# First attention layer: VectorE's work redistributed between the four counting steps of a period, and Q's rope over two periods

### Which function is being tuned?

```python
q = (h @ Wq.T).reshape(B, S, 32, 32).transpose(0, 2, 1, 3)
k, v = (h @ Wk.T), (h @ Wv.T)          # 8 heads each, repeated 4 times
qr, kr = apply_rope(q, cos, sin), apply_rope(k, cos, sin)
draft = einsum('bhqd,bhkd->bhqk', qr, kr) + causal
_, keep = top_k(draft, 128)
scores = draft / sqrt(32) + mask(keep)  # min outside keep and in the future
out = (softmax(scores) @ v) ... @ Wo.T
x = x + out
```

### What was edited?

VectorE's `nearest` is split into its three passes (`turn`, `mask`, `top`), and they are spread over the counts: part of them stands behind `first_step` and `next_step(K, 1)` instead of ahead of them, and the first two `turn` stand ahead of the next period's `first_threshold`. Q's rope moves from the end of period 1 to the middle of period 2, K's from the end of period 2 to the middle of period 3, and the low halves of both go behind `choose` in period 3. TensorE's wait for the free product bank (`pv_free`) goes behind the third block of scores. The projections are made at one place of the period, one each in periods 0 and 1, two in period 2, V's transposition in period 3. GpSimd's lists follow (Q's high halves at the end of period 2, K's in period 3 ahead of the deviation).

```diff
-            return [[("p", it, 0), ("p", it, 1)], [("p", it, 2), ("p", it, 3)], [("v", it)], []][K % 4]
+            return [[("p", it, 0)], [("p", it, 1)], [("p", it, 2), ("p", it, 3)], [("v", it)]][K % 4]
...
                 by_keys(1)
-                pe.wait_ge(a["pv_free"], K)
                 for n, (j, i, kt) in enumerate(todo):
-                    if n == 3:
-                        between(0)
                     if n == 6:
-                        between(1)
+                        between()
                     pe.wait_ge(a["st_free"], AT_ST["b", K, j, i, kt] + 1)
                     if n + 2 < len(todo):
                         by_keys(n + 2)
+                    if n == 0:
+                        pe.wait_ge(a["pv_free"], K)
...
+                    def between():
+                        if more:
+                            make(more[0])
+                        if K0 <= K - 1 < K1:
                             flag(K - 1)
-                        if n == 1 and K + 1 < K1:
+                        if K + 1 < K1:
                             if (K + 1) % 4 == 0:
                                 stacked((K + 1) // 4)
                             scores(K + 1)
+                        if len(more) > 1:
+                            make(more[1])
...
-                        if k < len(more):
-                            made(more[k])
+                        if k == (2, 3)[K % 4 < 2] and more:
+                            made(more[0])
...
+                    if len(more) > 1:
+                        made(more[1])
                     if K + 1 < K1:
                         maxima(K + 1)
...
                 for K in range(K0, K1):
-                    if K > K0:
-                        nearest(K - 1, 0)
+                    held, more = K > K0, (K // 4 + 1) % NG
+                    if held:
+                        turn(K - 1, 2, 4)
+                        mask(K - 1, 0, 4)
+                        top(K - 1, 0, 2)
                     first_step(K)
+                    if held:
+                        top(K - 1, 2, 4)
                     if K - 3 >= K0:
                         finalize(K - 3)
-                    if K > K0:
-                        nearest(K - 1, 1)
+                    if held:
+                        turn(K - 1, 4, 8)
+                        mask(K - 1, 4, 8)
+                    if K % 4 >= 2 and more:
+                        rope(K // 4 + 1, K % 4 - 2)
                     next_step(K, 1)
-                    if K > K0:
+                    if held:
+                        top(K - 1, 4, 8)
                         choose(K - 1)
+                    if K % 4 == 3 and more:
+                        low_halves(K // 4 + 1, 0)
+                        low_halves(K // 4 + 1, 1)
                     next_step(K, 2)
...
                     sides(K)
+                    turn(K, 0, 2)
                     if K + 1 < K1:
                         first_threshold(K + 1)
-                    if K % 4 in (1, 2) and (K // 4 + 1) % NG:
-                        rope(K // 4 + 1, K % 4 - 1)
...
                 for K in range(4 * NG * b, 4 * NG * (b + 1)):
+                    more = K // 4 % NG + 1 < NG
+                    if K % 4 == 3 and more:
+                        stack_high(K // 4 + 1, 1)
                     if not last_of_batch(K):
                         deviation(K + 1)
-                    if K % 4 in (1, 2) and K // 4 % NG + 1 < NG:
-                        stack_high(K // 4 + 1, K % 4 - 1)
+                    if K % 4 == 2 and more:
+                        stack_high(K // 4 + 1, 0)
```

More of the change, by code:

```diff
@@ L505, in between @@
                             scores(K + 1)
-                    if more:
-                        make(more[0])
+                        if len(more) > 1:
+                            make(more[1])
                     if K - 2 >= K0:
@@ L650, in rope, with low_halves @@
                 dve.wait_ge(a["roped"][m], it + 1)
+            def low_halves(it, m):
+                x, sh = ((a_NX, a_SH), (a_KX, a_KSH))[m]
                 if it >= 2:
@@ L737, in sides, with turn, mask @@
                 step(dve.tensor_tensor(a_L[:, 0:w, 0], t, sigma, ALU.mult))
[L739 to L743, removed]
+            def turn(K, x0, x1):
+                for x, (j, i, h) in list(enumerate(columns(K)))[x0:x1]:
                     where, n = span_of(K, j, h)
                     ch.mark(dve.tensor_scalar(a_D[:, where], a_S[:, K % 2, where], a_sigma[:, K % 2, x:x + 1], None, ALU.mult))
+            def mask(K, x0, x1):
                 ch.reached(dve)
-                for x, (j, i, h) in own:
+                for x, (j, i, h) in list(enumerate(columns(K)))[x0:x1]:
                     where, n = span_of(K, j, h)
@@ L750, in nearest, with top @@
                                                      in1=a_D[:, where], op0=ALU.is_ge, op1=ALU.subtract, reverse1=True))
+            def top(K, x0, x1):
                 ch.reached(dve)
-                for x, (j, i, h) in own:
+                for x, (j, i, h) in list(enumerate(columns(K)))[x0:x1]:
                     ch.mark(dve.max(a_L[:, x, 1:9], a_D[:, span_of(K, j, h)[0]]))
@@ L821, in aatt_vector @@
                     rope(b * NG, m)
+                    low_halves(b * NG, m)
                 scores_out(K0)
@@ L842, in aatt_vector @@
                     sides(K)
+                    turn(K, 0, 2)
                     if K + 1 < K1:
                         first_threshold(K + 1)
-                    if K % 4 in (1, 2) and (K // 4 + 1) % NG:
-                        rope(K // 4 + 1, K % 4 - 1)
                 K = K1 - 1
                 finalize(K - 2)
-                nearest(K, 0)
-                nearest(K, 1)
+                turn(K, 2, 8)
+                mask(K, 0, 8)
+                top(K, 0, 8)
                 choose(K)
@@ L871, in build @@
             for K in range(4 * NG * bb, 4 * NG * (bb + 1)):
+                more = K // 4 % NG + 1 < NG
+                if K % 4 == 3 and more:
+                    POOL_LIST += [("high", K // 4 + 1, 1, n) for n in range(2 * HG)]
                 POOL_LIST += [("sd", K + 1)] if not last_of_batch(K) else []
-                if K % 4 in (1, 2) and K // 4 % NG + 1 < NG:
-                    POOL_LIST += [("high", K // 4 + 1, K % 4 - 1, n) for n in range(2 * HG)]
+                if K % 4 == 2 and more:
+                    POOL_LIST += [("high", K // 4 + 1, 0, n) for n in range(2 * HG)]
         POOL_AT = {key: n for n, key in enumerate(POOL_LIST)}
```

### What did one profiled run look like?

The page is one execution under the profiler, slowest core; times in us unless marked ns, Lnnn a source line. Parts: engine busy times, 40 slices in busy tenths (PEclk is TensorE's granted clock), DMA queues, the critical chain, the costliest instruction groups (busy, mean ns, idle before and its releaser), DMA issues. The chain is left out here.

```text
span 6606.2 us, 78135 instructions
## 1 busy us (share of the span) xinstructions
PE 4554.1 (69%) x29040; PEld 2621.5 (40%) x29040; DVE 4092.0 (62%) x9147; ACT 2507.4 (38%) x5615; POOL 989.7 (15%) x713
## 2 busy tenths in 40 slices
PE   5504556555585555665555769679998989998698
PEld 3302333333333333333333335356554455563354
DVE  5888777787725877778878221466675367663212
ACT  3514556555613555565556110113333023332000
POOL 1101111011001111101110000053342134430000
PEclk8655666666587666666666889779999989999899
DMA  1000000000021000000000220200002200002301
GB/s 50 3 1 8 8 8 3 9 8 3 26 80 43 3 8 9 8 4 9 8 3 10 92 90 0 86 28 18 26 21 69 80 23 22 26 15 86 106 0 51
DMA packets 120561, 190.41 MB, mean 29 GB/s; under 512 B 28594, under 2 KB 78386, under 8 KB 120180
## 3 DMA queue, kind: packets, MB, share of 16 engines
q1 hardware_dynamic: 120180, 185.50, 8.2%
HBM read 135.13 MB, written 50.33 MB: 28 GB/s over the span
## 5 line engine op out<-in xcount | busy, mean ns | idle before, releaser
L580 ACT ACTIVATE junk<-a_arena 128x1024 bf16<-128x1024 f32 (+6 forms) x1792 | 1457.5, 816 | 200.0 <-DVE a_arena L727 121.7
L444 PE MATMUL bank<-QS,KS 97*128 97x512 f32 x576 | 380.6, 661 | 956.0 <-DVE a_arena L808 738.8
L402 PE MATMUL bank<-KS,QS 96*128 96x512 f32 (+2 forms) x704 | 380.8, 628 | 516.6 <-DVE a_arena L667 246.6
L588 ACT ACTIVATE a_arena<-bank 128x512 f32<-128x512 f32 x576 | 321.7, 592 | 952.4 <-PE bank L449 930.3
L1432 DVE TENSOR_REDUCE b_arena<-bank 128x1 f32<-128x512 f32 (+3 forms) x768 | 408.2, 556 | 318.2 <-PE bank L1123 181.4
L444 PEld LDWEIGHTS bank<-QS,KS 97*128 97x128 f32 x576 | 143.0, 248 | 1094.7 <-DVE a_arena L808 749.0
L1319 ACT ACTIVATE b_arena<-bank 128x512 f32<-128x512 f32 (+3 forms) x768 | 339.9, 491 | 513.4 <-PE bank L1151 266.9
L902 POOL TENSOR_TENSOR a_arena<-a_arena,halves 128x4 f32<-128x4 f32 (+1 forms) x64 | 96.6, 1510 | 2780.9 <-DVE a_arena L685 2780.9
L1670 PE MATMUL bank<-arena 128*128 128x512 f32 x1024 | 487.8, 599 | 25.2 <-ACT arena L1734 25.2
L1512 POOL CAST QK_B<-b_arena 32x1024 fp32r<-32x1024 f32 x256 | 418.1, 1633 | 556.7 <-DVE b_arena L1415 523.6
L667 DVE TENSOR_SCALAR_CACHE_REDUCE a_arena<-bank 128x1024 f32<-128x1024 f32 (+6 forms) x448 | 358.5, 823 | 118.2 <-PE bank L403 74.2
(11 more groups left out here) (237 smaller groups left out, 9016.7 us busy)
## 6 DMA issues: line engine op xcount, KB each, us to landing
b_arena<-in_b_w SPq DMA_DIRECT2D x48, 512.0 KB, 3.5
a_arena<-n_L_attn_a_hidden_states SPq DMA_DIRECT2D x32, 512.0 KB, 3.5
arena<-x SPq DMA_DIRECT2D x32, 512.0 KB, 13.3
b_arena<-x SPq DMA_DIRECT2D x32, 512.0 KB, 4.4
a_arena<-in_a_wq SPq DMA_DIRECT2D x16, 512.0 KB, 3.8
ot<-a_arena SPq DMA_DIRECT2D x128, 64.0 KB, 1.7
a_arena<-in_a_wo SPq DMA_DIRECT2D x16, 512.0 KB, 6.9
a_arena<-ot SPq DMA_DIRECT2D x16, 512.0 KB, 7.3
```

Of the source, the lines that this page charges most:

```text
L402: pe.matmul(dst[:, c:c + w], q, keys[:, c:c + w], start=True, stop=(c + w < n))
L444: pe.matmul(dst.rearrange("p (h n) -> p h n", h=HG), a_KS[0:97, par, kt * P:kt * P + P], a_QS[0:97, par, :, i * P:i * P + P], start=True, ...
L580: act.activation(a_junk[:, m % 2, 0:n], a_S[:, K % 2, where], ACT.Sign, bias=a_t[:, K % 2, k, x:x + 1], scale=-1.0, accum_out=a_acc[:, K % ...
L588: act.activation(a_PT[:, n, :], st_slot(key), ACT.Exp, scale=EXP_SCALE).then_inc(a["st_free"], 1)
```

### What were the times without the change?

| what | value |
|---|---|
| median of 3 runs | 6610.71 us (6605.14 to 6611.06) |
| the profiled execution's own time | 6608.16 us |
| its span in the profile | 6606.2 us, TensorE's mean granted clock 0.777 |
| TensorE, VectorE, ScalarE, GpSimd busy | 69%, 62%, 38%, 15% of the span |
| first attention layer, VectorE between 300 and 1000 us | 574.91 us busy of 700 |
| the same stretch, TensorE and ScalarE | 306.74 and 309.77 us busy |
| VectorE's wait ahead of a step for a count (L702), whole span | 434.8 us |
| TensorE's wait for `finalize` (L444, released by L808) | 738.8 us |

### What was expected?

VectorE sets the first attention layer's pace. Four periods fall from 199.5 to 180.5 us, 19 a group; 16 groups give 304, about 290 as a batch's last group has no rope: 6610.7 - 290, about 6320 us, range 6215 to 6430.

### Did it help?

The kernel now needs 4.4% less time.

The changed kernel takes 6315.34 us (median of 4 runs, 6314.79 to 6318.19) against 6609.8 us for the kernel before, measured with it: the ratio is 0.9557, with a 95% interval of 0.9540 to 0.9573, so 294.5 us less. The profiled execution took 6314.88 us.

What follows compares the result with a forecast made beforehand.

Steps and rivals of the forecast that it cites:

- the place of TensorE's wait for the product bank: Period 1: the bank wait delays ScalarE's second count and VectorE idles 8.03 us; moving it helps save 7 us.
- Q's rope: Period 2: rope and low halves, about 13 us, delay work overlapping counts; halves leave, rope fills waits: 62.8 to about 47.
- period 1: Second count follows the first step by its own order, first step waits less: 49.5 to 42.5 us, 7 less.
- its rival, a slower kernel: First layer: each period waits 6 us behind projections and halves, period 2 keeps its length; about 6650 us; slower, chance 0.07.
- period 3: Takes halves, second projection delays maxima before first count; gives back about 4 us of waits and K's old halves' place: 51.
- the 40.2 us of period 0: Period 0 of a head group in the first attention layer: taken as 40.2 us before, to stay near 40.
- the two large maxima in period 1: Period 1: first step no longer waits for two of the four large maxima; included in the 7 us less.

### Why was the prediction right in its total, and which of its steps missed?

The total: 6320 us was predicted and 6315.3 us measured, 294.5 us less than before. The main cause is the one that the prediction named first, the place of TensorE's wait for the product bank. But the steps behind the total held only in part: the cause pays in other periods than the one named, the rope's move saved little, periods 1 and 3 missed in size or reason, one number was read from the wrong group, and one term was not named. That these misses came to almost nothing together is luck.

The main cause held. The prediction said that ScalarE's second count (each period searches its thresholds by four counts on ScalarE, which VectorE waits for) started late because the third exponential stands ahead of it in ScalarE's order, and that exponential's scores stood behind TensorE's wait for the product bank, which VectorE frees in `finalize`. The kernel before shows it in period 1, first VectorE's new threshold for the second count, then ScalarE:

```profile
1512.81 0.17 DVE L710 TENSOR_TENSOR a_arena<-a_arena 128x8 f32<-128x8 f32 x1
```
```profile
1516.44 0.60 ACT L588 ACTIVATE a_arena<-bank 128x512 f32<-128x512 f32 x1 [8.00 <-PE bank L449]
1516.94 1.03 ACT L580 ACTIVATE junk<-a_arena 128x896 bf16<-128x896 f32 x1
```

The threshold was written at 1513.0 us, and the count began only at 1516.94, right behind the exponential, which had waited 8.00 us for its scores. The Trainium skill, "TensorE: Matmul & The Clock Gate", section "Architectural detail: the array is 16× 32×32, not 1× 128×128", says that ScalarE's and VectorE's queues are strictly first in, first out; this case's trace agrees, as the count waited 4 us behind the exponential although its threshold was there. With TensorE's wait put back alone, the changed kernel gained only 137.1 us instead of 294.5; with the wait moved alone, the kernel before gained 123.8. So one line's place on TensorE is worth 123.8 us by itself and 157.4 us with the rest of the change, 42 to 53% of the gain. What the prediction missed here is where it pays: it credited period 1 alone with 7 us (with the shorter way to the first step), while putting the wait back costs 2.7 us in period 0, 5.5 in period 1, nothing in period 2 and 2.3 in period 3, and moving it alone gains 2.3, 3.9 and 2.8 us in periods 1, 2 and 3.

Step that missed, Q's rope: the prediction took 15.8 us off period 2 for dividing it and put 4 us onto period 3, 11.8 us less a group. The two periods came out close to that, from 62.8 to 45.3 us and from 47.0 to 51.6, together 12.9 us less. But with rope and halves put back whole at the periods' ends they take 57.4 and 42.2 us, only 2.7 more than in the changed kernel, and the whole kernel lost only 48.3 us. So the rope's division mostly moved time from period 2 to period 3, and 10.2 of the 12.9 us come from the other parts of the change.

Step that missed, period 1: 42.5 us were predicted, 45.1 measured. The prediction knew that the projection now stands ahead of the flag, the tiny product that tells `repair` whether any row needs it, and priced it only in its rival, a slower kernel. It does cost: VectorE's `repair` waited 82.8 us in 24 places, in periods 0 and 1 of twelve groups, for the flag behind a projection of 7.94 us. With that projection made earlier in periods 0 and 1, ahead of TensorE's wait for the bank, the flag's wait went, and the kernel took 43.4 us less than the changed one, with period 1 at 43.4 us. That is less than the wait of 82.8 us; at least in part this is so because the projection then delays the exponentials ahead of the third count (VectorE's wait there grew from 4.34 to 5.57 us).

Step that missed, period 3: the length of 51 us came out, but in part for another reason than the one given. TensorE's second projection does delay the maxima and ScalarE's first count, but VectorE does not wait for that count: its first step stands 11.3 us behind the threshold, without a wait, at 1488.51 us, and ScalarE had ended the count and begun the exponentials behind it at 1486.10 us. VectorE comes late by its own passes, which are slowed while GpSimd writes Q's high halves beside them. Below are ScalarE's and GpSimd's rows, then VectorE's in period 3 of the changed kernel, then VectorE's in period 3 of the last group, where GpSimd writes no halves:

```profile
1486.10 1.08 ACT L586 ACTIVATE a_arena<-bank 128x512 f32<-128x512 f32 x2
```
```profile
1477.01 11.73 POOL L914 CAST QS<-a_arena 32x1024 fp32r<-32x1024 f32 x8 [0.16 <-POOL a_arena L922]
```
```profile
1477.17 0.90 DVE L700 TENSOR_TENSOR a_arena<-a_arena 128x8 f32<-128x8 f32 x1
1477.99 1.92 DVE L745 TENSOR_SCALAR a_arena<-a_arena 128x768 f32<-128x768 f32 x2
1479.94 6.79 DVE L751 SCALAR_TENSOR_TENSOR a_arena<-a_arena 128x768 f32<-128x768 f32 x4
1486.77 1.82 DVE L757 MAX8 a_arena<-a_arena 128x8 f32<-128x768 f32 x2
1488.51 0.25 DVE L705 SCALAR_TENSOR_TENSOR a_arena<-a_arena 128x8 f32<-128x8 f32 x1
...
1507.99 4.96 DVE L662 TENSOR_TENSOR QS<-a_arena 32x1024 fp32r<-32x1024 f32 x4
```
```profile
1651.23 1.14 DVE L745 TENSOR_SCALAR a_arena<-a_arena 128x768 f32<-128x768 f32 x2
1652.41 3.80 DVE L751 SCALAR_TENSOR_TENSOR a_arena<-a_arena 128x768 f32<-128x768 f32 x4
1656.25 1.82 DVE L757 MAX8 a_arena<-a_arena 128x8 f32<-128x768 f32 x2
```

The same four masks take 6.79 us beside GpSimd's copies and 3.80 without, the two scalings 1.92 and 1.14, and the threshold 0.90 us instead of 0.17; together that is 4.5 us, and the maxima take 1.82 us in both. An estimate from these rows: without the copies VectorE would reach its first step about 4.5 us earlier, near 1484.0 us, and then wait some 2 us for the count, so the copies set about 2.4 us of the step's lateness and hide the delay that the prediction had counted on. In return Q's low halves take 4.96 us now that GpSimd is done when they run, against 7.14 before. The Trainium skill, "SBUF — State Buffer", section "Who interferes with whom", says that a VectorE instruction with two SBUF inputs, or in a two-port mode, contends with a GpSimd instruction that reads SBUF, and one with a single input outside those modes does not; the trace agrees, with the mask (two inputs) slowed by a factor of 1.8 and the maximum (one input) not at all. The scalings, with one input besides the factor of each row, were slowed by a factor of 1.7, and whether they ran in a two-port mode is not shown. No run here moved GpSimd's copies alone, so the share of period 3 that they carry is read from these rows only.

Number from the wrong group: the 40.2 us of period 0 belonged to a group without projections. In the others it took 44.4 us and now takes 42.3, about 2 us of gain a group that the prediction did not have.

A term that the prediction named nowhere: the first two scalings now run while GpSimd computes the deviation. With them put back behind the threshold the kernel lost 77.7 us, and VectorE again waited 59.9 us in 63 places. The split of the maxima, put back, lost 40.5 us; of it the prediction had only the two large maxima in period 1. The four parts put back one by one lose 157.4, 77.7, 48.3 and 40.5 us, 323.9 together, 29 us more than the whole gain. With about 15 us of uncertainty in each, it is not shown whether the parts overlap or the projections' place takes the rest back. So the total came out within 5 us of the forecast because the misses cancelled: a group gained 1.9 us more than forecast in period 0 and 1.7 more in period 2, 2.6 less in period 1 and 0.6 less in period 3, in sum 19.4 us where 19 were forecast.

The prediction also named a way to a slower kernel, in which each period waits 6 us behind the projections and halves in TensorE's order and period 2 keeps its length, and priced it at 6650 us. That does not follow from its own terms: with 6 us more in each of four periods and period 2 at 62.8 us a group would take about 220 us instead of 199.5, and 16 groups would bring the time to about 6940 us, not 6650. Of these waits the flag's came, 2.8 to 4.1 us in two periods of a group.

### What carries over to other kernels?

When an engine idles for a result, follow the chain through the orders of all engines: here VectorE waited for ScalarE, ScalarE for TensorE, and TensorE for a bank that VectorE itself freed late, while the instruction behind that wait did not need the bank. A semaphore wait belongs directly ahead of the first instruction that needs it; moving this one was worth 123.8 us alone. Work that waits for nobody (two scalings of 1.0 to 1.4 us together) pays in the gap in which its engine waits for another one. Large independent work (a projection of 8 us) should not stand ahead of a small result that the busiest engine needs. Read each period of a repeating pattern in the middle of the pattern, not at its end, where part of the work is missing. When a part of a change shortens one stretch and lengthens the next, put that part back alone before it is credited: here period 2 shrank by 17.5 us in each group, and putting the rope back, the step credited with it, cost 48.3 us in the whole kernel, some 3.5 us in each of the 14 groups that have one to make.

### What did the runs show of the hardware?

VectorE's masks beside GpSimd's copies take 6.79 us instead of 3.80, and a small operation on 8 columns took 0.90 us there instead of 0.17 (the first threshold at 1477.17 us), while its maxima are not slowed. The kernel before shows the same for scalings: four of 128x896 took 5.48 us beside the copies (first row, GpSimd writing from 1555.53 to 1569.04 us), and 2.47 us with GpSimd idle (second row, from the changed kernel with the first two scalings put back behind the threshold).

```profile
1562.67 5.48 DVE L745 TENSOR_SCALAR a_arena<-a_arena 128x896 f32<-128x896 f32 x4
```
```profile
1459.30 2.47 DVE L745 TENSOR_SCALAR a_arena<-a_arena 128x896 f32<-128x896 f32 x4
```
